# VK and attention products in plain float32, with new engine orders, in a fused ViT block

**Profile.** The page is one execution under the profiler, slowest core; times in us unless marked ns, Lnnn a source line. Parts: engine busy times, 40 slices in busy tenths (PEclk is TensorE's granted clock), DMA queues, the critical chain, the costliest instruction groups (busy, mean ns, idle before and its releaser), DMA issues.

```text
span 208.7 us, 2788 instructions
## 1 busy us (share of the span) xinstructions
PE 196.5 (94%) x954; PEld 158.9 (76%) x954; DVE 114.0 (55%) x231; ACT 99.9 (48%) x178; POOL 49.1 (24%) x60
## 2 busy tenths in 40 slices
PE   7979989899999998898997999999999999999990
PEld 7446468698889886786885888888888888888870
DVE  6499899969166736154355156232773223242465
ACT  5355848723366546047335074544536354453520
POOL 7189609824326001002002100000450000000031
PEclk9999999999999999999999999999999999999998
DMA  5994099100696100000000000000130000000005
GB/s 144 327 385 151 10 352 387 60 2 3 241 357 228 33 0 0 0 3 0 0 2 0 0 3 0 0 0 0 50 129 27 0 0 0 0 0 0 0 0 201
DMA packets 8955, 16.14 MB, mean 77 GB/s; under 512 B 1264, under 2 KB 1264, under 8 KB 8944
## 3 DMA queue, kind: packets, MB, share of 16 engines
q1 hardware_dynamic: 8944, 16.00, 22.0%
HBM read 13.90 MB, written 2.10 MB: 77 GB/s over the span
## 4 chain that ended last, share of the span: by engine, by line
PE 71%; DVE 12%; issue 8%; DMA 3%; POOL 2%; ACT 2%; SPq 1%; POOLq 0%
PE ps L840 25%; PE ps L855 23%; PE ps L948 10%; PE ps L918 4%; DMA uf_raw<-uf_t 3%; PE ps L936 3%; DVE st L623 2%; PE ps L889 2%; PE ps L900 2%; POOL x2t_lo L393 2%; DVE k_lo L694 1%; DVE vk_lo L711 1%; DVE u L604 1%; DVE h_sb L786 1%; PE ps L999 1%
## 5 line engine op out<-in xcount | busy, mean ns | idle before, releaser
L456 ACT ACTIVATE hid<-ps,us 128x512 f32<-128x512 f32 x32 | 22.1, 689 | 62.9 <-PE ps L840 62.9
L840 PE MATMUL ps<-x2t_hi,up_sgn 128*128 128x512 f32 (+1 forms) x136 | 51.1, 380 | 0.0
L840 PE MATMUL ps<-x2t_lo,up_sgn 128*128 128x512 f32 (+1 forms) x136 | 50.6, 377 | 0.0
L855 PE MATMUL ps<-dn_sgn,hid_hi 128*128 128x512 f32 x120 | 47.0, 392 | 0.0
L855 PE MATMUL ps<-dn_sgn,hid_lo 128*128 128x512 f32 x120 | 46.8, 390 | 0.0
L661 DVE CAST hid_hi<-hid 128x512 fp32r<-128x512 f32 x31 | 14.0, 452 | 59.0 <-ACT hid L456 59.0
L840 PEld LDWEIGHTS ps<-x2t_lo,up_sgn 128*128 128x128 f32 x136 | 25.6, 188 | 4.6
L840 PEld LDWEIGHTS ps<-x2t_hi,up_sgn 128*128 128x128 f32 x136 | 25.6, 188 | 4.5
L401 POOL TENSOR_TENSOR h_sb<-scaled,h_sb 128x512 f32<-128x512 f32 x6 | 7.8, 1320 | 81.1 <-DVE scaled L674 81.1
L855 PEld LDWEIGHTS ps<-dn_sgn,hid_lo 128*128 128x128 f32 x120 | 22.5, 188 | 4.6
L855 PEld LDWEIGHTS ps<-dn_sgn,hid_hi 128*128 128x128 f32 x120 | 22.5, 188 | 4.6
(11 more groups left out here) (158 smaller groups left out, 316.5 us busy)
## 6 DMA issues: line engine op xcount, KB each, us to landing
up_raw<-w_up SPq DMA_DIRECT2D x4, 1024.0 KB, 9.0
w_sb<-w_qkv SPq DMA_DIRECT2D x6, 512.0 KB, 8.2
dn_raw<-w_down SPq DMA_DIRECT2D x2, 1024.0 KB, 7.1
out<-h_sb SPq DMA_DIRECT2D x8, 256.0 KB, 2.0
dn_raw<-w_down SPq DMA_DIRECT2D x1, 1536.0 KB, 12.1
wp_raw<-w_proj SPq DMA_DIRECT2D x1, 1024.0 KB, 12.2
dn_raw<-w_down SPq DMA_DIRECT2D x1, 512.0 KB, 3.2
uf_raw<-uf_t SPq DMA_DIRECT2D x1, 256.0 KB, 7.2
```

Source lines behind the costliest of these rows:

```text
L456: nc.scalar.activation(hid[:, step % 2, :], ps[:, step % 2, :], ACT.Relu, scale=us[:, bass.ds(c, 1)]).then_inc(relu_done, 1)
L840: last = mm(ps[:, step % 2, tokens], up_sgn[:, step % 2, t, :], x2t[chunk][part][:, t, tokens], start=(part == 0 and t == 0), stop=(part = ...
L855: last = mm(ps[:, acc_bank[chunk][i], :], half[:, step % 2, i * P:(i + 1) * P], dn_sgn[:, step % 2, :], start=(begin and part == 0), stop= ...
```

**Old kernel.**

- median of 3 executions: 210.41 us (210.39 to 210.75)
- the profiled execution: 210.5 us, span 208.7 us, granted TensorE clock 0.995
- TensorE busy (PE): 196.5 us, 94% of the span
- VectorE (DVE) / ScalarE (ACT) / GpSimd (POOL): 114.0 / 99.9 / 49.1 us
- chain that ended last: PE 71%, DVE 12%, issue 8%, DMA 3%, POOL 2%, ACT 2%

**Task.**

```python
uf = unfold(x)                                        # (4, 64, 256): 8x8 patches
h  = (sum(uf*uf, 1)[:, :, None] - 2*einsum('bkl,nk->bln', uf, blocks) + sum(blocks*blocks, 1)) / 64   # (4, 256, 512)
# attention on y = layernorm(h)
q, k, v = split(y @ w_qkv.T)                          # heads of 32 channels
q, k = relu(q), relu(k); v_pad = pad(v, one more row of 1.0)
vk  = einsum('bhen,bhdn->bhed', v_pad, k)
o   = einsum('bhed,bhdn->bhen', vk, q)
o   = o[:, :, :-1] / (o[:, :, -1:] + 1e-15)
h   = h + (o @ w_proj.T + b_proj)
# feed-forward net on layernorm(h)
hidden = relu(layernorm(h) @ sign(up_weight).T * up_scale)
h   = h + hidden @ sign(down_weight).T * down_scale * output_scale
```

**Modification.** The products of the `VK` and `out` steps take their operands as plain float32: `g_sb`, `v_sb`, `q0`, `q1` and `vk` replace the pairs of halves, each of the products is one matmul instead of three, and all the work that made the halves is gone (the low halves of q, v, G and vk, the high half of vk, and the copies `kq_full`). A q bank is free when ScalarE has read it. The orders of all engines, the bank table and `held` are new. The low halves of `aT2` and `aT3` are made by VectorE and no longer by GpSimd. The late steps `out6`, `out7` and `proj5` to `proj7` wait with `read_out` for ScalarE's copy of a transposed tile instead of with `low_half` for its subtraction by GpSimd. The load of `w_down` waits for the fourth VK only. The kq, G, proj and feed-forward products keep their three or two passes.

```diff
--- before.py
+++ after.py
@@ -57,15 +57,14 @@
...
                                                ("ba", [P, CT, P], f32), ("bc", [P, CT, P], f32), ("bt_raw", [P, C], f32))
-        k_again, g_hi, g_lo, blk, uft, sq_junk = early(
-            ("k_again", [P, 2, 4, C], f32), ("g_hi", [P, 2, C], f32r), ("g_lo", [P, 2, C], f32r),
+        k_again, g_sb, bc_again, blk, uft, sq_junk = early(
+            ("k_again", [P, 2, 4, C], f32), ("g_sb", [P, 2, C], f32), ("bc_again", [P, 2, C], f32),
             ("blk", [P, CT, PIX], f32), ("uft", [P, TT, PIX], f32), ("sq_junk", [P, TT, PIX], f32))
-        _, _, kq_full = early(("k_too", [P, 2, 4, C], f32), ("g_too", [P, 4, C], f32), ("kq_full", [P, 2, C], f32))
         dn_raw = sb("dn_raw", [P, ST, C])
-        q0_hi, q0_lo = early(("q0_hi", [P, CT, CH], f32r), ("q0_lo", [P, CT, CH], f32r))
+        (q0,) = early(("q0", [P, CT, CH], f32))
         x2t1_hi, x2t1_lo = sb("x2t1_hi", [P, CT, CH], f32r), sb("x2t1_lo", [P, CT, CH], f32r)
         ha, hb = early(("ha", [P, C], f32r), ("hb", [P, C], f32r))
-        q1_hi, q1_lo = sb("q1_hi", [P, CT, CH], f32r), sb("q1_lo", [P, CT, CH], f32r)
+        q1 = sb("q1", [P, CT, CH])
         x2t0_hi, x2t0_lo = sb("x2t0_hi", [P, CT, CH], f32r), sb("x2t0_lo", [P, CT, CH], f32r)
         u1, u2, ma, mb, xa, xa_hi, xa_lo = early(
             ("u1", [P, TOK], f32r), ("u2", [P, TOK], f32r), ("ma", [P, 2 * C], f32r), ("mb", [P, 2 * C], f32r),
...
-        v_hi, v_lo = sb("v_hi", [P, CT, G1], f32r), sb("v_lo", [P, CT, G1], f32r)
-        vk = sb("vk", [P, CT, G1])
-        vk_hi, vk_lo = sb("vk_hi", [P, 2, CT, G1], f32r), sb("vk_lo", [P, 2, CT, G1], f32r)
+        v_sb, vk = sb("v_sb", [P, CT, G1]), sb("vk", [P, 2, CT, G1])
...
 
-        pe_order = steps("kq0 kq1 kq2 kq3 M2 kq4 kq5 kq6 G0 kq7 G1 kq8 kq9 VK0 kq10 kq11 VK1 kq12 kq13 kq14 G2 kq15 out0 "
-                         "G3 out1 VK2 out2 aT0 out3 aT1 proj0 aT2 VK3 proj1 aT3 proj2 xT0 out4 proj3 xT1 out5 xT2 aT4 "
-                         "xT3 early0 early1")
-        act_order = steps("kq0 kq1 dup1 kq2 kq3 kq4 M2 kq5 G0 G1 kq6 kq7 kq8 kq9 kq10 VK0 kq11 kq12 kq13 copy12 copy13 G2 "
-                          "kq14 VK1 kq15 copy14 copy15 G3 aT0 aT1 VK2 aT2 aT3 x0 x1 x2 xT0 sign0 VK3 xT1 x3 "
-                          "xT2 xT3 aT4")
-        dve_order = steps("kq0 xa0 kq1 kq2 kq3 M2 kq4 G0 xa1 G1 kq5 VK0 kq6 kq7 kq8 kq9 kq10 vklo0 kq11 VK1 G2 out0 vklo1 "
-                          "out1 VK2 aT0 G3 out2 aT1 out3 proj0 proj1 proj2 VK3 out4 xT0 proj3 xT1 xT2 xT3 "
-                          "aT4 out5")
-        pool_order = steps("bias4 bias5 wp0 kq12 kq13 kq14 vklo2 kq15 aT2 aT3 vklo3 bias6 bias7")
...
+        pe_order = steps("kq0 kq1 kq2 kq3 M2 kq4 kq5 kq6 kq7 G0 kq8 G1 kq9 VK0 kq10 VK1 kq11 out0 kq12 G2 kq13 out1 "
+                         "kq14 VK2 G3 aT0 out2 aT1 kq15 proj0 out3 aT2 proj1 VK3 aT3 proj2 xT0 proj3 xT1 out4 xT2 "
+                         "out5 xT3 early0 aT4 early1")
+        act_order = steps("kq0 high1 dup1 kq1 kq2 kq3 kq4 M2 G0 kq5 kq6 kq7 G1 kq8 kq9 kq10 kq11 kq12 G2 kq13 kq14 "
+                          "aT0 aT1 G3 kq15 aT2 x0 aT3 x1 xT0 sign0 x2 xT1 x3 xT2 xT3 aT4")
+        dve_order = steps("scale1 low1 kq0 xa0 kq1 kq2 kq3 xa1 VK0 kq8 kq9 VK1 kq10 kq11 out0 out1 aT0 out2 aT1 "
+                          "proj0 VK2 out3 aT2 proj1 aT3 VK3 proj2 xT0 proj3 xT1 out4 xT2 xT3 out5 aT4")
+        pool_order = steps("wp0 bias4 bias5 bias6 bias7")
...
+        bank = {("kq", 4): (5,), ("kq", 5): (4,), ("kq", 6): (7,), ("kq", 7): (0,), ("G", 0): (1,), ("kq", 8): (2,),
+                ("G", 1): (6,), ("kq", 9): (5,), ("VK", 0): (3, 4), ("kq", 10): (1,), ("VK", 1): (6, 7),
+                ("kq", 11): (0,), ("out", 0): (2, 3), ("kq", 12): (5,), ("G", 2): (4,), ("kq", 13): (6,),
+                ("out", 1): (0, 1), ("kq", 14): (7,), ("VK", 2): (4, 5), ("G", 3): (7,), ("aT", 0): (3,),
+                ("out", 2): (0, 1), ("aT", 1): (6,), ("kq", 15): (2,), ("proj", 0): (3,), ("out", 3): (1, 2),
+                ("aT", 2): (6,), ("proj", 1): (3,), ("VK", 3): (1, 2), ("aT", 3): (5,), ("proj", 2): (0,),
+                ("xT", 0): (4,), ("proj", 3): (6,), ("xT", 1): (0,), ("out", 4): (1, 2), ("xT", 2): (4,),
+                ("out", 5): (6, 7), ("xT", 3): (5,), ("aT", 4): (4,)}
+        held = {"kq4": "M1", "kq7": "kq0", "G0": "kq1", "kq8": "kq2", "G1": "M2", "kq9": "kq4", "VK0": "kq3 kq5",
+                "kq10": "G0", "VK1": "G1 kq6", "kq11": "kq7", "out0": "kq8 VK0", "kq12": "kq9", "G2": "VK0",
+                "kq13": "VK1", "out1": "kq11 kq10", "kq14": "VK1", "VK2": "G2 kq12", "G3": "kq14", "aT0": "out0",
+                "out2": "out1", "aT1": "kq13", "kq15": "out0", "proj0": "aT0", "out3": "out2 kq15", "aT2": "aT1",
+                "proj1": "proj0", "VK3": "out3", "aT3": "VK2", "proj2": "out2", "xT0": "VK2", "proj3": "aT2",
+                "xT1": "proj2", "out4": "VK3", "xT2": "xT0", "out5": "proj3 G3", "xT3": "aT3", "early0": "xT1",
+                "aT4": "xT2", "early1": "out4"}
 
...
             return [k for k in mine if k[0] in ("aT", "xT")].index(key)
 
-        by_pool = [("aT", 2), ("aT", 3), ("xT", 4), ("xT", 5), ("xT", 6)]
...
-            return {"kq": (kq_lo, i + 1) if i < 12 else (kq_copy, i - 11), "M": (m_dup, 4) if i == 1 else (vl_done, 1),
-                    "G": (gl_done, i + 1), "VK": (vk_full, i + 1), "out": (att_done, 2 * (i + 1)),
+            return {"kq": (kq_lo, k_tile(i) + 1) if is_k(i) else (kq_hi, i + 1), "M": (m_dup, 4) if i == 1 else (v_done, 1),
+                    "G": (g_out, i + 1), "VK": (vk_full, i + 1), "out": (att_done, 2 * (i + 1)),
...
-            sp.wait_ge(kq_plo, 4)
...
-                elif kind == "kq":
-                    pool.wait_ge(kq_copy, i - 11)
-                    nc.gpsimd.tensor_tensor(q1_lo[:, i % 4, :], kq_full[:, i % 2, :], q1_hi[:, i % 4, :].bitcast(f32),
-                                            ALU.subtract).then_inc(kq_plo, 1)
-                elif kind == "vklo":
-                    pool.wait_ge(vkh_done, i + 1)
-                    pool.wait_ge(out_done, TPB * (i - 1))
-                    nc.gpsimd.tensor_tensor(vk_lo[:, i % 2], vk[:], vk_hi[:, i % 2].bitcast(f32),
-                                            ALU.subtract).then_inc(vkl_done, 1)
...
                                      scale=us[:, bass.ds(c, 1)]).then_inc(relu_done, 1)
 
             for kind, i in act_order:
-                if kind == "dup":
+                if kind == "high":
+                    high_half(ma, slice(C, 2 * C), 5, m_done, 2, m_hi)
+                elif kind == "dup":
                     duplicates(ma, mb, slice(C, 2 * C), 5, 2, m_lo, m_dup)
                 elif kind == "M":
                     act.wait_ge(m_done, 3)
-                    act.wait_ge(v_zero, 2)
-                    nc.scalar.activation(v_hi[0:BIAS + 1, :, 0:P],
+                    act.wait_ge(v_zero, 1)
+                    nc.scalar.activation(v_sb[0:BIAS + 1, :, 0:P],
                                          ps[0:BIAS + 1, 6, :].rearrange("p (g c) -> p g c", g=CT),
-                                         ACT.Copy).then_inc(vh_done, 1)
+                                         ACT.Copy).then_inc(v_done, 1)
                 elif kind == "kq":
                     act.wait_ge(kq_done, i + 1)
                     if is_k(i):
@@ -473,25 +453,13 @@
                             act.wait_ge(g_done, (t - 4) // TPB + 1)
                         dst = k_hi[:, t % 4, :]
                     else:
-                        dst = qs[i // 8][0][:, i % 4, :]
+                        dst = qs[i // 8][:, i % 4, :]
                     nc.scalar.activation(dst, one_bank((kind, i)), ACT.Relu).then_inc(kq_hi, 1)
-                elif kind == "copy":
-                    act.wait_ge(kq_done, i + 1)
-                    if i == 12:
-                        act.wait_ge(xa_done, 2)
-                    if i >= 14:
-                        act.wait_ge(kq_plo, i - 13)
-                    nc.scalar.activation(kq_full[:, i % 2, :], one_bank(("kq", i)), ACT.Relu).then_inc(kq_copy, 1)
                 elif kind == "G":
                     act.wait_ge(g_done, i + 1)
                     if i >= 2:
                         act.wait_ge(vk_done, i - 1)
-                    nc.scalar.activation(g_hi[0:XW, i % 2, :], ps[0:XW, bank[kind, i][0], :], ACT.Copy).then_inc(gh_done, 1)
-                elif kind == "VK":
-                    act.wait_ge(vk_full, i + 1)
-                    if i >= 2:
-                        act.wait_ge(out_done, TPB * (i - 1))
-                    nc.scalar.activation(vk_hi[:, i % 2], vk[:], ACT.Copy).then_inc(vkh_done, 1)
+                    nc.scalar.activation(g_sb[0:XW, i % 2, :], ps[0:XW, bank[kind, i][0], :], ACT.Copy).then_inc(g_out, 1)
                 elif kind in ("aT", "xT"):
                     act.wait_ge(t_done, turn(pe_order, (kind, i)) + 1)
                     if kind == "aT" and i >= 2:
...
```

(97 more changed lines are left out.)

**Effect.** The edit saved 4.8% of the run time.

The changed kernel takes 199.71 us (median of 4 executions, 199.3 to 201.01) against 210.4 us, a ratio of 0.9519 with a 95% interval of 0.9486 to 0.9552.

What follows compares the result with a forecast made beforehand. TensorE was taken to bound the kernel where the change acts: 3.2 us from shorter groups, 3.0 from late waits and 1.0 from early waits make 7.2, less 0.4 given back: 210.4 - 6.8 = 203.6 us, range 201.9 to 206.0.

Steps and rivals of the forecast that it cites:

- all three terms: On TensorE: shorter VK and out groups 3.2 us, late waits 3.0 us, early waits 1.0 us, together 7.2 us.
- Price of a plain float32 product at 132 columns: VK and out groups: 0.255 us a product, 1.02 us a group; twelve groups lose 12 x 0.27 = 3.2 us.
- Price of the three passes: VK and out groups before: twelve split products take 1.31 or 1.29 us, 0.32 us for one product of three passes.
- Late waits: Three late projections wait for ScalarE's copy, not GpSimd's 1.27 us subtraction: 3.0 of 3.3 us saved.
- Early waits: Ahead of first G (`k_lo`) and first out (`vk_lo`), 0.6 us each: `vk_lo` wait goes, other partly covered; 1.0 us.
- The 0.4 us given back: Loss of 0.4 us for the new bank table and two transposed low halves VectorE inherits from GpSimd.
- The rival of exposed weight loads: VK and out: products cost 0.40 us, groups lose 3.8 us, late waits kept, 1 us new waits; about 213 us; slower 0.06.

**Why the time fell by more than was predicted.**

The main cause: TensorE bounds this kernel throughout, and its sequence got 10.6 us shorter by three terms that add up. Shorter VK and out products give about 5.2 us (5.4 us by the measured times: with three float32r passes put back for each product, over the same operands and without low halves, the changed kernel took 204.85 us). Late projections that wait for ScalarE's copy instead of GpSimd's subtraction give 3.7 to 3.9 us (the changed kernel with these waits put back took 203.34 us; the old kernel with nothing but these waits changed took 205.88 instead of 209.78 us). The end of two early waits gives 1.3 to 1.9 us (with both other parts taken back the changed kernel still took 208.15 against 209.44 us). The forecast was 203.6 us, the measured time is 199.71 us. The direction and what was to get shorter were right, but all three terms were too small, and 0.4 us was given back that the kernel did not lose.

The lengths of two stretches in the traces, from the start of `kq4` to the start of `proj4` and from there to the start of the step behind `proj7`, show the terms side by side; what lies behind takes 91.0 or 91.1 us in each kernel:

| kernel | first stretch, us | second, us |
|---|---|---|
| before | 45.0 | 47.9 |
| before, only the late waits changed | 45.1 | 44.3 |
| before, only the products changed | 42.1 | 47.1 |
| after | 39.0 | 43.4 |
| after, late waits put back | 39.0 | 47.1 |
| after, three passes put back | 43.2 | 44.3 |
| after, both put back | 43.2 | 47.9 |

1. **Price of a plain float32 product at 132 columns: too high, the largest miss.** The prediction took 0.255 us for one, between 0.285 us from four products at the start of the kernel and 0.26 us scaled down from one of 512 columns there. Under load eight records (four products) follow each other every 0.112 us, 0.225 us a product and 0.90 us a group, not 1.02: 1.4 us over twelve groups. The samples were the trouble. Of the eight records behind the 0.285 us the first three started 0.213 us apart and the last five 0.112, as TensorE doubled its pace between them; and the other figure was a busy time, which runs on past the start of the next matmul. By starts, four products of 512 columns took 3.56 us (21.18 to 24.74 us in the kernel before), 0.89 us each, which by columns is 0.23 us at 132. That figure was in the trace and would have given the measured price.

2. **Price of the three passes: slightly too low.** The prediction took 1.29 us for a group off the chain. Starts show another 0.05 us behind a group of float32r passes, as the next wide pass comes at 0.28 us instead of 0.23. The difference of a group is then 0.43 us and not 0.27, and for twelve groups 5.2 us and not 3.2: 2.0 us of the 3.9 us miss.

3. **Late waits: right in mechanism, undersized.** They were taken as 3.0 of the 3.3 us that the list of waits shows. That list counts a wait from the modelled end of the last matmul. The timeline of the kernel before around `proj5` shows what the engine lost:

```profile
82.32 0.39 PE L855 MATMUL ps<-dn_sgn,hid_lo 128*128 128x512 f32 x1
84.03 0.50 PE L948 MATMUL ps<-wp_hi,at_hi 128*128 128x512 f32 x1 [1.32 <-POOL x2t_lo L393]
```

   From start to start are 1.71 us, 1.48 us more than the 0.23 us at which wide passes follow each other, where the list says 1.32. The three gaps add up to 3.8 us that way. The same place after the change:

```profile
75.73 0.39 PE L808 MATMUL ps<-dn_sgn,hid_lo 128*128 128x512 f32 x1
76.11 0.50 PE L896 MATMUL ps<-wp_hi,at_hi 128*128 128x512 f32 x1
```

   0.38 us, so 0.15 us is left. The three gaps shrank by 3.5 us, the stretch that holds them by 3.7 us (table), and by the measured times the term is 3.9 us: 0.5 to 0.9 us more than forecast.

4. **Early waits: right, undersized in the same way.** The waits for `k_lo` ahead of the first G and for `vk_lo` ahead of the first out were put at 1.0 us of their 1.2, the first as covered in part only. By starts they cost 0.8 us each, and the change removed both whole; what was left of the change without the products and the late waits measured 1.3 us (0.8 to 1.8) by the times and 1.9 us by the trace. Whether the new orders or the dropped halves did it is open.

5. **The 0.4 us given back: wrong.** It was meant for the new bank table and for two subtractions that VectorE takes over from GpSimd. After the change TensorE has no wait at all between `kq4` and its own end (38.99 us busy of 38.99 in the attention stage), so nothing came back. VectorE has over 8 us less to do than before.

6. **The rival of exposed weight loads: did not happen.** The prediction named 0.40 us a product as the way to about 213 us; the measured price is 0.225 us. Its terms (3.8 us for the groups, no gain from the late waits, 1 us of new waits) would make 215 us, or 214 with the early waits gone, and not 213.

Products and late waits are independent of each other: in the traces each costs the same to 0.2 us with and without the other (table). The products do need the rest of the change for their full worth: put alone into the old kernel, where the low halves were still made and waited for, they gave 3.9 us instead of 5.4 us. The two VK groups ahead of the first out gave nothing there, because `vk_lo` came no sooner and the wait for it grew from 0.6 to 1.2 us, and the first projection was held up by 0.4 us.

By the stretches 5.2 + 3.7 + 1.9 = 10.8 us stand against 10.6 us between the two traces; by ratios 8.8 + 1.3 = 10.1 us against 10.7 us between the medians, within the uncertainty of the ratios.

**What to carry to other kernels.**

Where TensorE never rests, price an operation from the starts of successive records deep inside a loaded stretch, never from busy times and never from the first microseconds of the kernel, and measure a wait from start to start too. Price each form at its own width: by these rows a float32 product split into three reduced passes is the cheaper one at 512 columns (0.68 against 0.89 us) and the dearer one at 132 (0.34 against 0.225 us), and the plain form needs no halves from any other engine. When a step waits for a bank, let it wait for the last reader of the bank; one more subtraction of 1.27 us behind that reader cost TensorE 1.3, 0.8 and 1.3 us at three steps here.

**What the runs showed of the hardware.**

**A plain product got cheaper with its columns, a float32r pass did not.** Start to start inside a run of the same form, a plain float32 product (two records) takes 0.86 us at 512 columns, 0.89 with the step behind it, and 0.225 us at 132: about a quarter, as the columns are. A float32r pass takes 0.23 us at 512 columns, 0.12 us at 256 (59.06 to 59.18 us after the change) and still 0.112 us at 132, where its columns alone would make it 0.06. So three passes lose to a plain product at 132 columns because they stop getting shorter. Every one of these records has a weight load of its own in the trace, and in the narrow groups the loads too start 0.112 us apart. The Trainium skill, page "TensorE: Matmul & The Clock Gate", section "LDWEIGHTS (loading the stationary operand)", gives a load's time in nanoseconds as its columns divided by 1.2, an estimate of 107 ns for 128 columns; the 0.112 us between narrow passes lies 5% above it. That the load is what sets this pace fits the numbers, but no run here isolated it. The same skill, page "FP8 and Floating Point Precision", section "TensorE Precision Notes", says that true float32 takes four passes through the array. The traces agree at both widths if a pass is priced by its columns (0.89 us against four times 0.23, 0.225 against four times 0.06); with four passes at the 0.112 us that a narrow float32r pass takes, one would have forecast 0.45 us and a slower kernel.

**The first products ran at half pace, in a stretch for which the trace has no clock.** The first sixteen records, plain products of 128 columns, started 0.213 us apart from the second on, where later ones of that width start 0.112 us apart. The view prints a granted clock of 1.00 there (stretch in us: length, then busy and records of PE, PEld, DVE, ACT and POOL, clock, DMA share, GB/s):

```profile
3.30:4.30 1.00, 1.00 (x7) 1.00 (x7) 0.74 (x3) 0.73 (x3) 0.94 (x2) 1.00 0.90 184
```

But the trace's own record of the clock begins only at 5.39 us in the kernel before, with the upper level, and ahead of it the view and the PEclk row show full clock for want of a record. The pace doubles at that very point: records start 0.213 us apart up to 5.32 us, the one running then is followed after 0.147 us, and from 5.47 us on they start 0.112 us apart. After the change the record begins at 5.94 us and the pace doubles at 5.95 us, and the other five traces show the same between 5.2 and 6.3 us. That fits the lower level (1.2 GHz) ahead of that point, which no row shows directly.

**A VectorE subtraction was held up by GpSimd, and the first such case was the early wait.** In the kernel before, `vk_lo` on VectorE took 2.35 and 1.74 us, while a subtraction of nearly the same size (`hid_lo`), which also reads both operands from the on-chip buffer, takes 0.69 us with GpSimd at rest. Subtractions beside it that read one operand from the accumulator banks took 0.68 us while GpSimd was busy. Timelines of VectorE and GpSimd (start us, us busy):

```profile
36.32 2.35 DVE L711 TENSOR_TENSOR vk_lo<-vk,vk_hi 128x528 fp32r<-128x528 f32 x1
...
39.81 0.68 DVE L698 TENSOR_TENSOR g_lo<-ps,g_hi 98x512 fp32r<-98x512 f32 x1
...
41.72 1.74 DVE L711 TENSOR_TENSOR vk_lo<-vk,vk_hi 128x528 fp32r<-128x528 f32 x1
```

```profile
33.48 4.63 POOL L380 TENSOR_TENSOR wp_lo<-wp_raw,wp_hi 128x2048 fp32r<-128x2048 f32 x1
...
41.62 1.28 POOL L383 TENSOR_TENSOR q_lo<-kq_full,q_hi 128x512 fp32r<-128x512 f32 x1 [0.55 <-ACT kq_full L484]
```

Both times it ended 0.56 us after GpSimd's instruction: 38.67 after 38.11, and 43.46 after 42.90 us. The old kernel with only the products changed gives two more cases:

```profile
33.24 4.61 POOL L380 TENSOR_TENSOR wp_lo<-wp_raw,wp_hi 128x2048 fp32r<-128x2048 f32 x1
...
35.81 2.61 DVE L711 TENSOR_TENSOR vk_lo<-vk,vk_hi 128x528 fp32r<-128x528 f32 x1
...
41.37 0.70 DVE L711 TENSOR_TENSOR vk_lo<-vk,vk_hi 128x528 fp32r<-128x528 f32 x1
...
41.37 1.83 POOL L383 TENSOR_TENSOR q_lo<-kq_full,q_hi 128x512 fp32r<-128x512 f32 x1 [0.56 <-ACT kq_full L484]
```

The first `vk_lo` started 2.04 us ahead of the end of `wp_lo`, where it had been 1.79 us, and still ended 0.57 us after it; that is why shorter products could not bring it forward. The second started together with GpSimd's `q_lo`, and now VectorE took its 0.70 us and GpSimd 1.83 us instead of 1.28. The Trainium skill, page "SBUF — State Buffer", section "🔬 SBUF: two separate sides", says that a VectorE instruction with two operands in that memory and a GpSimd instruction that reads it exclude each other for their whole length, and that the one which starts first holds up the other. These four cases agree with it; no run here moved `wp_lo` away to see the wait vanish.
